# The halves of each head in q and k: exchanged by DMA, or by a TensorE product

**Trace summary.** How to read it: one execution, slowest core, us unless ns; L and a number is a source line. 1 busy time by engine, 2 the same in 40 slices (tenths; PEclk the granted TensorE clock), 3 DMA queues, 4 the chain that set the end, 5 groups by cost and what they waited for, 6 DMA issues and landing times.

```text
span 2326.9 us, 33750 instructions; the slowest of 8 cores (2301.8 to 2326.9 us)
## 1 busy us (share of the span) xinstructions
PE 1643.0 (71%) x10259; PEld 780.2 (34%) x10259; DVE 1759.5 (76%) x1578; ACT 1225.2 (53%) x1770; POOL 1167.4 (50%) x561
## 2 busy tenths in 40 slices
PE   1215767667676635877867777777739999967999
PEld 0103434333333323333422222222214444453444
DVE  6868999999999966999789887877756777760111
ACT  1526676665545523555468889899943444430000
POOL 5067788888888841444534444444423555540000
PEclk9756777878879876888957778888869999988999
DMA  5415100141010047885533333333346222115342
GB/s 147 135 47 91 37 19 28 28 91 37 19 37 19 19 118 155 175 171 147 114 81 77 87 83 95 82 86 83 91 107 193 73 73 72 52 53 151 131 144 89
DMA packets 217185, 205.84 MB, mean 88 GB/s; under 512 B 113457, under 2 KB 177522, under 8 KB 216882
## 3 DMA queue, kind: packets, MB, share of 16 engines
q1 hardware_dynamic: 195234, 193.81, 30.3%
q0 software_dynamic: 20912, 8.72, 3.3%
q10 hardware_dynamic: 864, 1.15, 0.1%
HBM read 145.71 MB, written 58.26 MB: 88 GB/s over the span
## 4 chain that ended last, share of the span: by engine, by line
PE 37%; DVE 21%; ACT 12%; issue 11%; DVEq 6%; DMA 6%; POOL 3%; POOLq 2%; SPq 1%; ACTq 1%
PE ps L1380 12%; DVE h_s L698 11%; PE ps L1477 6%; ACT prob L1276 5%; PE ps L1228 4%; PE ps L1206 3%; PE ps L1481 2%; POOL hc_s L712 2%; DMA swp<-raw 2%; ACT dA_s L628 2%; PE ps L797 2%; POOLq L209 2%; PE ps L536 1%; DVEq L1299 1%; DVEq L739 1%
## 5 line engine op out<-in xcount | busy, mean ns | idle before, releaser
L712 POOL TENSOR_TENSOR hc_s<-h_s,C_b 128x1024 bf16<-128x1024 f32 x256 | 549.7, 2147 | 115.5 <-DVE h_s L698 89.6
L1276 ACT ACTIVATE prob<-ps,shf_s 128x512 bf16<-128x512 f32 (+3 forms) x640 | 357.8, 647 | 75.0 <-PE ps L1206 35.3
L628 ACT ACTIVATE dA_s<-delta_b,w_acol 128x1024 bf16<-128x1024 bf16 x256 | 291.3, 1141 | 136.1 <-DVE h_s L698 135.1
L751 POOL TENSOR_TENSOR q_v<-q_v,q_rs 128x1024 f32<-128x1024 f32 (+1 forms) x84 | 193.4, 2302 | 312.9 <-DVE q_rs L743 312.8
L787 POOL TENSOR_TENSOR q_w<-q_r,q_ns 128x1024 bf16<-128x1024 bf16 (+1 forms) x132 | 246.9, 1871 | 199.5 <-DVE q_r L770 199.5
L536 PE MATMUL ps<-diag,uT_s 128*128 128x128 bf16 x2048 | 189.2, 247 | 208.2 <-DVE h_s L698 206.0
L698 DVE TENSOR_TENSOR_SCAN h_s<-dA_s,carry,ps 128x1024 f32<-128x1024 bf16 x128 | 289.6, 2322 | 8.3 <-PE ps L536 7.9
L698 DVE TENSOR_TENSOR_SCAN h_s<-dA_s,ps 128x1024 f32<-128x1024 bf16 x128 | 282.8, 2264 | 16.0 <-PE ps L536 14.4
L536 PEld LDWEIGHTS ps<-diag,uT_s 128*128 128x128 bf16 x2048 | 148.8, 111 | 334.7 <-issue 331.7
L1228 PE MATMUL ps<-prob,v_s 128*64 128x512 bf16 (+3 forms) x640 | 145.0, 448 | 81.7 <-ACT av_s L1262 81.5
L1380 PE MATMUL ps<-wg_b,xqT 128*128 128x512 bf16 (+1 forms) x768 | 169.8, 364 | 27.8 <-DMA xqT<-xq_scr 22.4
(11 more groups left out here) (138 smaller groups left out, 2800.8 us busy)
## 6 DMA issues: line engine op xcount, KB each, us to landing
q_v<-w_gate SPq DMA_DIRECT2D x22, 512.0 KB, 4.1
q_v<-w_up SPq DMA_DIRECT2D x22, 512.0 KB, 4.1
hq_t<-hq_scr SPq DMA_DIRECT2D x16, 704.0 KB, 4.3
hq_scr<-hT SPq DMA_DIRECT2D x80, 128.0 KB, 1.8
xa<-x SPq DMA_DIRECT2D x16, 512.0 KB, 8.6
C_b<-c_scr SPq DMA_DIRECT2D x32, 256.0 KB, 6.8
xp_s<-x SPq DMA_DIRECT2D x16, 512.0 KB, 4.3
x_scr<-xp_s SPq DMA_DIRECT2D x16, 512.0 KB, 3.2
```

The source lines that it names most:

```text
L628: act.activation(slot(t["dA_s"], s % 3, HF), slot(t["delta_b"], u % 2, HF), Act.Exp, scale=t["w_acol"][:, dc * 16 + n:dc * 16 + n + 1]).th ...
L712: pool.tensor_tensor(slot(P.t["hc_s"], s % 5, HF), slot(P.t["h_s"], s % 3, HF), slot(P.t["C_b"], n, HF), Alu.mult).then_inc(P.sem("sc_hc"), 1)
L751: pool.tensor_tensor(blocks(slot(P.t["q_v"], k % 3, 1024)[:, 0:w], w), blocks(src, w), rs, Alu.mult).then_inc(P.sem("q_v"), 1)
L1276: act.activation(slot(P.t["prob"], (2 * V + hh) % 8, 512)[:, lo:512], P.bank(2 * (V % 2) + hh)[:, lo:512], Act.Exp, bias=P.t["shf_s"][:, c ...
```

**Starting point.**

| what | value |
|---|---|
| time, median of 3 runs | 2324.21 us (2322.75 to 2324.22) |
| profiled execution: its own time / span of its slowest core | 2328.65 / 2326.9 us |
| whole span, busy: PE, DVE, ACT, POOL | 1643.0, 1759.5, 1225.2, 1167.4 us |
| 903 to 1100 us, the units of q and k (197 us): PE, DVE, ACT, POOL busy | 151.3, 174.1, 106.9, 84.4 us |
| the same stretch: granted TensorE clock, DMA share | 0.86, 0.74 |
| 1100 to 1140 us, units of v: PE, DVE busy | 36.6, 33.4 of 40 us |
| scan stage, slices 8 to 13 of 40: DVE, POOL | nine, eight tenths |

**Task.**

```
def _rotate(x, cos, sin):
    x1 = x[..., 0::2]
    x2 = x[..., 1::2]
    rx1 = x1 * cos - x2 * sin
    rx2 = x1 * sin + x2 * cos
    return jnp.stack([rx1, rx2], axis=-1).reshape(x.shape)
...
qkv = (x @ w_qkv).reshape(b, n, 3, N_HEADS, D_HEAD)
...
q = _rotate(q, cos, sin)
k = _rotate(k, cos, sin)
scores = jnp.einsum('bhqd,bhkd->bhqk', q, k) / math.sqrt(D_HEAD)
```

**Patch.** PE exchanges the halves: a product of `raw` with `permb`, an identity whose blocks of 32 columns are exchanged in pairs, goes to PSUM banks 4 and 5, and DVE multiplies it with the sine from there. The four transfers for each unit go. The projections have two pairs of banks in place of three, `raw` has three slots, and DVE rotates one turn later.

```diff
+def perm_vector(P, dve):
+    to, src = (P.t[nm][:].rearrange("p (a b i) -> p a b i", a=2, b=2) for nm in ("permb", "c_identb"))
+    dve.tensor_copy(to[:, :, 0, :], src[:, :, 1, :])
+    dve.tensor_copy(to[:, :, 1, :], src[:, :, 0, :]).then_inc(P.sem("perm_in"), 1)
...
 def qk_unit(P, pe, m):
-    if m >= 3:
-        pe.wait_ge(P.sem("qk_evicted"), m - 2)
+    if m >= 2:
+        pe.wait_ge(P.sem("qk_evicted"), m - 1)
...
-            mm = pe.matmul(P.bank(2 * (m % 3) + j), ...
+            mm = pe.matmul(P.bank(2 * (m % 2) + j), ...
...
+def qk_swap(P, pe, w):
+    pe.wait_ge(P.sem("qk_evicted"), w + 1)
+    pe.wait_ge(P.sem("perm_in") if w == 0 else P.sem("rot_done"), max(w, 1))
+    for j in range(2):
+        mm = pe.matmul(P.bank(4 + j), P.t["permb"][:], slot(P.t["raw"], w % 3, HF)[:, j * 512:(j + 1) * 512],
+                       start=True, stop=True)
+    mm.then_inc(P.sem("qk_swapped"), 1)
...
 def v_unit(P, pe, vu):
-    b = 2 * ((32 + vu) % 3)
+    b = 2 * (vu % 2)
-    pe.wait_ge(P.sem("qk_evicted"), min(30 + vu, 32))
-    if vu >= 3:
-        pe.wait_ge(P.sem("v_evicted"), vu - 2)
+    pe.wait_ge(P.sem("qk_evicted"), min(31 + vu, 32))
+    if vu >= 2:
+        pe.wait_ge(P.sem("v_evicted"), vu - 1)
...
 def qkv_tensor(P, pe):
+        if 1 <= m < 33:
+            qk_swap(P, pe, m - 1)
         if 4 <= m < 36:
             qk_norms(P, pe, m - 4)
...
 def qkv_scalar(P, act):
-            if m >= 2:
-                act.wait_ge(P.sem("rot_done"), m - 1)
-            act.copy(slot(t["raw"], m % 2, HF), P.bank(2 * (m % 3), 2)).then_inc(P.sem("qk_evicted"), 1)
+            if m >= 3:
+                act.wait_ge(P.sem("rot_done"), m - 2)
+            act.copy(slot(t["raw"], m % 3, HF), P.bank(2 * (m % 2), 2)).then_inc(P.sem("qk_evicted"), 1)
...
 def qk_rotate(P, dve, m):
-    raw, sw = slot(t["raw"], m % 2, HF), slot(t["swp"], m % 2, HF)
-    dve.wait_ge(P.sem("qk_evicted"), m + 1)
+    raw, sw = slot(t["raw"], m % 3, HF), t["swp"][:]
+    dve.wait_ge(P.sem("qk_swapped"), m + 1)
     dve.wait_ge(P.sem(f"rot_tab{hf}"), 32 * (m // 4 + 1))
-    dve.wait_ge(P.sem(f"rot_swapped{m % 2}"), 64 * (m // 2 + 1))
     dve.tensor_tensor(raw, raw, slot(t["cos_t"], hf, HF), Alu.mult)
-    dve.tensor_tensor(sw, sw, slot(t["sin_t"], hf, HF), Alu.mult)
+    dve.tensor_tensor(sw, P.bank(4, 2), slot(t["sin_t"], hf, HF), Alu.mult)
...
 def qkv_vector(P, dve):
-        if 1 <= m < 33:
-            qk_rotate(P, dve, m - 1)
+        if 2 <= m < 34:
+            qk_rotate(P, dve, m - 2)
...
 def qkv_sync(P, sp):
-            sp.wait_ge(P.sem("qk_evicted"), m + 1)
-            if m >= 2:
-                sp.wait_ge(P.sem("rot_done"), m - 1)
-            for g in range(4):
-                sp.dma_start(out=slot(t["swp"], s, HF)[32 * g:32 * g + 32, :],
-                             in_=slot(t["raw"], s, HF)[32 * (g ^ 1):32 * (g ^ 1) + 32, :]).then_inc(P.sem(f"rot_swapped{s}"), 16)
```

More of the change, by code:

```diff
@@ L154 @@
     ("wqk", 128, 4 * 1024, BF16, 141 * K), ("wv0", 128, 4096, BF16, 149 * K), ("wv1", 128, 4096, BF16, 141 * K),
-    ("cos_t", 128, 2 * HF, BF16, 157 * K), ("sin_t", 128, 2 * HF, BF16, 161 * K), ("raw", 128, 2 * HF, BF16, 165 * K),
-    ("swp", 128, 2 * HF, BF16, 169 * K), ("sq_s", 128, 2 * HF, BF16, 1280), ("nm", 128, 128, F32, 5376),
+    ("cos_t", 128, 2 * HF, BF16, 157 * K), ("sin_t", 128, 2 * HF, BF16, 161 * K), ("raw", 128, 3 * HF, BF16, 165 * K),
+    ("swp", 128, HF, BF16, 171 * K), ("permb", 128, 128, BF16, 140 * K), ("sq_s", 128, 2 * HF, BF16, 1280), ("nm", 128, 128, F32, 5376),
     ("avT", 128, 8 * T, BF16, 12 * K), ("prob", 128, 4 * 1024, BF16, 141 * K), ("av_s", 128, 2 * 1024, F32, 149 * K),
@@ L903, in lnc_vector @@
 def lnc_vector(P, dve):
+    perm_vector(P, dve)
     for g in range(4):
@@ L984, in qk_unit @@
     pe.wait_ge(P.sem(f"wqk_in{dc % 2}"), 16 * (2 * (dc // 2) + 2))
-    if m >= 3:
-        pe.wait_ge(P.sem("qk_evicted"), m - 2)
+    if m >= 2:
+        pe.wait_ge(P.sem("qk_evicted"), m - 1)
     for kc in range(8):
         for j in range(2):
-            mm = pe.matmul(P.bank(2 * (m % 3) + j), slot(t["wqk"], 2 * (dc % 2) + qk, 1024)[:, kc * 128:(kc + 1) * 128],
+            mm = pe.matmul(P.bank(2 * (m % 2) + j), slot(t["wqk"], 2 * (dc % 2) + qk, 1024)[:, kc * 128:(kc + 1) * 128],
                            t["xn2T"][:, kc * T + hf * HF + j * 512:kc * T + hf * HF + (j + 1) * 512],
@@ L1064, in qkv_scalar @@
             act.copy(t["v_s"][:].rearrange("p (k h m) -> p k h m", k=16, h=16)[:, 2 * kp:2 * kp + 2, 8 * vh:8 * vh + 8, :],
-                     P.bank(2 * (m % 3), 2).rearrange("p (k h m) -> p k h m", k=2, h=8)).then_inc(P.sem("v_evicted"), 1)
+                     P.bank(2 * (m % 2), 2).rearrange("p (k h m) -> p k h m", k=2, h=8)).then_inc(P.sem("v_evicted"), 1)
         if 3 <= m < 35:
@@ L1154, in qkv_sync @@
         if m < 32:
-            s = m % 2
             if m // 2 % 2 == 0:
```

**Forecast.** The prediction took DVE, not the transfers, to set the pace in the q and k units. Its terms, -16 - 11 + 17 + 13 + 2 = +5 us, gave 2329 us, with a range of 2312 to 2341.

**After the run.** Run time went up by 2.0%.

The changed kernel takes 2371.69 us (median of 4 runs, 2370.04 to 2372.97) against 2324.22 us: a ratio of 1.020, with a 95% interval of 1.0181 to 1.0218, or 47 us more.

What follows compares the result with a forecast made beforehand.

Steps and rivals of the forecast that it cites:

- fits in its idle time: In the q and k units PE, busy 151.3 of 197 us, was to do its added work while otherwise idle.
- Waits for the transfers: In the q and k units, DVE's idle time ending with a landing of swp: at most 16.1 us saved.
- waits for the exchange: Banks 4 and 5 are single: DVE waits about 0.8 us for two products every second unit, 13 us in 16 pairs.
- The sine product from PSUM: On DVE, it loses its fast bf16 form: 1.2 us each, 0.5 more than 0.68, or 17 us for 32.
- The stall with POOL: DVE's sine product, held apart from POOL's product, should run beside it from PSUM: 11 us won of 19 us excess.
- Two pairs of banks: Two pairs of banks for the projections instead of three may cost the v units some 2 us.

**Why the prediction was wrong.**

The forecast was 5 us more, at 2329 us; 47 us more were measured.

**The step that failed is that DVE would go on setting the pace while PE's added work "fits in its idle time".** The sum counted DVE's own work and waits, and priced PE's new work by PE's idle time. It did not follow the new wait through PE's order. The next projection stands behind the exchange in PE's program, so when the exchange of one unit waits for DVE to rotate the unit before, that projection waits too: in the trace it started 0.72 and 1.07 us after an exchange that had waited 4.3 us. ACT copies that projection before it takes the square that DVE's rounding needs, and DVE, which the change lets rotate one turn later, rounds before the rotation for which PE waits next. So the change closed a ring through PE, ACT and DVE, one passage for a pair of units: 14.67 us in one pair of the trace (PE 5.98, ACT 3.02, DVE 5.67), and 15.3 us in the mean of 16 pairs, against 12.0 us before. From the start of the first copy to the start of the last addition the q and k units took 244.3 us, 52.4 more than before; the first copy came 1.1 us earlier, and from the last addition to its end the stage is 4.9 us shorter (58.0 us against 62.9), which leaves the 46.4 us by which it grew.

**The ring is the main cause, and two independent cuts show it.** With the rotation alone put back by one turn, the changed kernel took 1.0050 times the time before (1.0033 to 1.0067), against 1.020. With the square for the quantization moved ahead of the copy on ACT and nothing else, it took 1.0008 times (0.9997 to 1.0019). The second is not all the ring's: the early square also takes waits out of the units of v, and from the last addition to its end the stage took 50.8 us there, against 58.0 in the changed kernel and 62.9 before. Over the q and k units alone the earlier rotation took 199.9 us and the early square 203.8, so the cuts removed 44 and 40 of the 52 us. Neither touches the exchange on PE, the banks or the sine product. In both kernels PE still waited some 42 us for rotations, as against 65.3 us in the changed kernel: such a wait, on an engine with time to spare, costs little until something that the pacing engine needs stands behind it in order. The cuts leave 8 and 12 us in the q and k units, where the forecast of a DVE-paced stage had 5 for all of it.

**The clock lengthened the ring.** After its wait of 4.3 us PE was granted 0.50 of full speed (1.2 GHz), and the projection on the ring then took 5.11 and 6.13 us, where one with no wait ahead of it ran at 1.00 (2.4 GHz) in about 3.4. With twelve useless products in the wait, the clock rose from 0.84 to 0.97 over the q and k units and the ratio fell from 1.020 to 1.0107, so about 22 of the 47 us hung on the clock. It is not all of the loss: at 0.97 that kernel was still 1.07% slower than before, while the kernel before ran these units at 0.86 and the two with the ring cut at 0.91. The Trainium skill, page "TensorE: Matmul & The Clock Gate", section "HAM oscillation", says that waits between groups of products can make each group start cold; the granted clocks here agree with that. The forecast had no term for the clock.

**The terms of the sum, one by one.**

- Waits for the transfers, 16 us to be saved: gone, and in their place waits for the exchange of 24.9 us, 7.0 of them at the start; 13 us had been forecast. Of the 16.1 us, 12.7 had stood before the first two rotations, so there was little to save in each later unit.
- The sine product from PSUM, estimated at 1.2 us: 1.218 us. Right.
- The stall with POOL, of which 11 us were to be won: the sine product escaped it wholly. Its shortest, median and longest in the kernel before, then in the kernel after (ns):

```profile
L1086 DVE TENSOR_TENSOR swp<-swp,sin_t x32: 677/684/2410, 912.5 to 1098.0; 128x1024 bf16<-128x1024 bf16 x32
```

```profile
L1105 DVE TENSOR_TENSOR swp<-ps,sin_t x32: 1217/1218/1220, 910.3 to 1148.7; 128x1024 bf16<-128x1024 f32 x32
```

  The 2410 ns are gone, and all 32 products take 1217 to 1220 ns. The Trainium skill, page "SBUF — State Buffer", section "Who interferes with whom", says that a DVE instruction with at most one input from SBUF, outside the modes with two ports, doesn't contend with GpSimd; these rows agree. POOL's product of 2.18 us at 1025.58 us ran beside one of them. The addition behind it, which reads two operands from SBUF, caught part of the stall: its mean rose from 692 to 908 ns, while the cosine product's fell from 825 to 688. The three operations of a rotation were busy 90.0 us in all, against 89.4 before; the forecast had 6 us more (17 - 11).
- Two pairs of banks, 2 us: with two pairs in the kernel before the ratio was 0.9999 (0.9988 to 1.0010). Nothing.

With the rotation one turn earlier, the 8 us that are left in the q and k units are mostly waiting: DVE waited 21.5 us for the exchange, where it had waited 16.1 for the transfers, and its three operations of a rotation were busy 89.4 us as before. With the early square it waited 22.3 us, and one more step of the quantization falls in the stretch (16 roundings for 15). What stays open is whether exchange banks in pairs would take these waits away, and what the early square would win in the kernel before, where DVE waited 10.2 us for it behind the q and k units; neither was run.

**What to carry to other kernels.**

When work moves to an engine that has idle time, follow what stands behind it in that engine's order: a wait that is new there holds all of it up, and if some of it leads back to the engine that is waited for, the queues form a ring whose length replaces the busiest engine's work as the pace. Before pricing such a change by busy time, write out one turn of each engine and look for a closed path; engines that wait for each other in a circle, while the busiest of them is busy for less time than before, are its sign in a profile. A ring can often be cut at its cheapest link: here one square moved ahead of one copy on a third engine gave back 40 of the 52 us, without touching the change itself.

**What the runs showed of the hardware.**

Useless work on PE in a wait paid: 180 recorded extra products, 41.3 us of PE's time, took about 22 us off the changed kernel, as the granted clock over the stretch rose from 0.84 to 0.97.

DVE's busy time fell by 17 us in the q and k units, 174.1 to 157.1, although one of its products there went from 0.68 to 1.22 us at its shortest: operations that had run long beside POOL's no longer met them, since the ring kept the two apart in time. The rounding to bf16 took 2.72 us where it started (1020.23 us) inside POOL's product of line 751 (1019.22 us, 2.65 us long), and 1.22 us where that product (1019.56 us, 1.92 us long) was over before it started (1024.14 us); in the mean 2732 ns before and 1225 after. In the kernel with the rotation one turn earlier they met again, and it took 2732 ns once more. That POOL is what held it up is read from this overlap; no run changed POOL's work alone. Less busy time here was a sign of a slower kernel.
